# Two exponentials of the same scores, in place of one and a copy

### What is the reference?

```python
x = x + xattn0(layernorm(x), ctx_768, ..., mask)    # mask: True is attended
x = x + xattn1(layernorm(x), ctx_768, ...)          # no mask

q = (x @ Wq).reshape(b, n, 16, 64).transpose(0, 2, 1, 3)
k, v = ...                                          # from context, likewise
attn = softmax(q @ k^T * 64 ** -0.5)
out = attn @ v  ->  reshape to rows of 1024  ->  @ Wo + bo
```

### Which lines change?

Ph is now the f16 result of an exponential of the scores in PSUM, where it was a copy of P32, and it is issued ahead of the fp32 exponential. It waits for scores g and for the output products of g-2, and the fp32 exponential waits for it. Pl waits for the fp32 exponential. In the loop both exponentials of g+2 are issued ahead of ScalarE's copies of step g, where one stood on either side of them.

```diff
@@ act_exp
-            act.wait_ge(t.sem("scores"), g + 1)
+            act.wait_ge(t.sem("p_high"), g + 1)
             if g >= 2:
                 act.wait_ge(t.sem("p_low"), g - 1)
             nc.scalar.activation(P32[0:n, at], PS[0:n, at], ACT.Exp).then_inc(t.sem("exp"), 1)
@@ act_high
-            act.wait_ge(t.sem("exp"), g + 1)
+            act.wait_ge(t.sem("scores"), g + 1)
             if g >= 2:
                 act.wait_ge(t.sem("out"), g - 1)
-            nc.scalar.activation(Ph[0:n, at], P32[0:n, at], ACT.Copy).then_inc(t.sem("p_high"), 1)
+            nc.scalar.activation(Ph[0:n, at], PS[0:n, at], ACT.Exp).then_inc(t.sem("p_high"), 1)
@@ act_attention
             for g in range(2):
+                act_high(act, t, g)
                 act_exp(act, t, g)
-                act_high(act, t, g)
             for g in range(B * t.n):
                 if g + 2 < B * t.n:
+                    act_high(act, t, g + 2)
                     act_exp(act, t, g + 2)
                 for e in t.events[g]:
                     if e[0] in ("head", "rows"):
                         act_misc(act, t, e)
-                if g + 2 < B * t.n:
-                    act_high(act, t, g + 2)
@@ dve_low
-            dve.wait_ge(t.sem("p_high"), g + 1)
+            dve.wait_ge(t.sem("exp"), g + 1)
```

### What did one profiled run look like?

The page is one execution under the profiler, slowest core; times in us unless marked ns, Lnnn a source line. Parts: engine busy times, 40 slices in busy tenths (PEclk is TensorE's granted clock), DMA queues, the critical chain, the costliest instruction groups (busy, mean ns, idle before and its releaser), DMA issues.

```text
span 739.1 us, 13450 instructions
## 1 busy us (share of the span) xinstructions
PE 617.7 (84%) x5565; PEld 392.2 (53%) x5565; DVE 535.8 (72%) x817; ACT 410.7 (56%) x503; POOL 78.7 (11%) x84
## 2 busy tenths in 40 slices
PE   3596899899697638798999999999999999346997
PEld 3242566576475433265666666665656676223332
DVE  4566978873435756689898888989898752465997
ACT  1353788786102404465767777676767882512553
POOL 2706700000000000000000000000000000820121
PEclk9798999999868658899999999999999999755999
DMA  9304200001400000000000000000000004400000
GB/s 230 49 1 120 73 1 3 1 2 35 110 3 0 1 0 0 0 2 2 1 2 1 2 2 1 2 2 1 2 1 2 2 2 126 131 1 0 2 0 15
DMA packets 25686, 17.21 MB, mean 23 GB/s; under 512 B 14084, under 2 KB 23556, under 8 KB 25604
## 3 DMA queue, kind: packets, MB, share of 16 engines
q1 hardware_dynamic: 25621, 16.30, 8.6%
HBM read 16.02 MB, written 0.26 MB: 22 GB/s over the span
## 4 chain that ended last, share of the span: by engine, by line
PE 59%; DVE 27%; issue 5%; ACT 4%; POOL 2%; DMA 1%; SPq 0%; DVEq 0%; ACTq 0%
DVE Pl L505 6%; PE PS L336 6%; PE PS L337 6%; PE PS L338 6%; PE PS L312 6%; PE PS L351 5%; PE PS L355 4%; PE PS L353 4%; PE PS L806 4%; PE PS L390 3%; DVE mx L513 3%; DVE Qh L518 2%; PE PS L326 2%; DVE rows L691 2%; DVE Ql L1293 1%
## 5 line engine op out<-in xcount | busy, mean ns | idle before, releaser
L505 DVE TENSOR_TENSOR Pl<-pool,Ph 128x1024 f16<-128x1024 f32 (+1 forms) x136 | 167.5, 1232 | 33.8 <-ACT Ph L463 33.1
L513 DVE TENSOR_REDUCE mx<-PS 128x1 f32<-128x401 f32 (+1 forms) x272 | 152.8, 580 | 39.4 <-PE PS L312 36.2
L454 ACT ACTIVATE pool<-PS 128x1024 f32<-128x1024 f32 (+1 forms) x136 | 139.0, 1022 | 65.6 <-PE PS L338 63.7
L463 ACT ACTIVATE Ph<-pool 128x1024 f16<-128x1024 f32 (+1 forms) x136 | 143.7, 1056 | 44.0 <-PE PS L355 42.9
L351 PE MATMUL PS<-ctxNh,Ph 128*128 128x97 f16 (+1 forms) x1088 | 157.1, 206 | 8.4 <-DVE pool L549 5.9
L355 PE MATMUL PS<-ctxNh,Pl 128*128 128x97 f16 (+1 forms) x1088 | 156.8, 207 | 0.0
L353 PE MATMUL PS<-ctxNl,Ph 128*128 128x96 f16 (+1 forms) x1088 | 156.4, 205 | 0.0
L351 PEld LDWEIGHTS PS<-ctxNh,Ph 128*128 128x128 f16 (+1 forms) x1088 | 105.8, 97 | 28.5 <-ACT Ph L463 10.5
L353 PEld LDWEIGHTS PS<-ctxNl,Ph 128*128 128x128 f16 (+1 forms) x1088 | 105.6, 97 | 12.9
L336 PE MATMUL PS<-Qh,ctxTh 104*128 104x512 f16 (+3 forms) x272 | 105.7, 389 | 2.8 <-DVE Qh L518 2.8
L355 PEld LDWEIGHTS PS<-ctxNh,Pl 128*128 128x128 f16 (+1 forms) x1088 | 105.6, 97 | 0.0
(11 more groups left out here) (247 smaller groups left out, 821.7 us busy)
## 6 DMA issues: line engine op xcount, KB each, us to landing
pool<-in_ctx_dram SPq DMA_DIRECT2D x8, 432.0 KB, 3.7
ctxTh<-in_L_ffn_w_dram SPq DMA_DIRECT2D x12, 256.0 KB, 5.4
pool<-in_ctx_dram SPq DMA_DIRECT2D x8, 144.0 KB
pool<-in_L_xattn_Wq_dram SPq DMA_DIRECT2D x2, 512.0 KB, 4.5
pool<-in_L_xattn_Wo_dram SPq DMA_DIRECT2D x2, 512.0 KB, 9.3
ctxTl<-in_L_ffn_w_dram SPq DMA_DIRECT2D x4, 256.0 KB, 6.0
pool<-in_L_xattn_Wkv_dram SPq DMA_DIRECT2D x2, 384.0 KB, 8.7
ch<-in_ch_dram SPq DMA_DIRECT2D x1, 552.0 KB, 7.8
```

The source lines that it names most:

```text
L454: nc.scalar.activation(P32[0:n, at], PS[0:n, at], ACT.Exp).then_inc(t.sem("exp"), 1)
L463: nc.scalar.activation(Ph[0:n, at], P32[0:n, at], ACT.Copy).then_inc(t.sem("p_high"), 1)
L505: nc.vector.tensor_tensor(Pl[0:n, at], P32[0:n, at], Ph[0:n, at], ALU.subtract).then_inc(t.sem("p_low"), 1)
L513: nc.vector.tensor_reduce(mx[:, b % 2, k:k + 1], o[:, 0:t.slices[k % t.ns][1]], X, ALU.max)\
```

### How long did it take before?

| | before |
|---|---|
| time, median of 3 runs | 741.57 us (739.84 to 742.95) |
| profiled execution, its time | 740.95 us |
| its span in the profile | 739.1 us |
| TensorE matmul busy | 617.7 us (84%) |
| VectorE busy | 535.8 us (72%) |
| ScalarE busy | 410.7 us (56%) |
| exponential into P32 (L454) | 136 x 1022 ns, 139.0 us |
| copy into Ph (L463) | 136 x 1056 ns, 143.7 us |
| difference into Pl (L505) | 136 x 1232 ns, 167.5 us |
| TensorE busy, 340 to 605 us (layer 1) | 255.67 of 265 us |
| TensorE busy, 92 to 178 us (layer 0) | 80.60 of 86 us |

### Faster or slower?

Change in run time: +8.2%.

| | before | after |
|---|---|---|
| time, median | 741.66 us (739.84 to 742.95, 4 runs) | 803.29 us (798.02 to 805.31, 4 runs) |
| ratio | | 1.082 (95% interval 1.077 to 1.088) |
| profiled execution: time, span | 740.95, 739.1 us | 802.95, 801.1 us |
| layer 0, first to last fp32 exponential | 106.7 us | 150.1 us |
| layer 1, first to last fp32 exponential | 302.5 us | 318.9 us |

The kernel is slower by 61.6 us. The last two rows are worked out from the starts of L454 in the two timelines (67.26 to 173.98 and 310.98 to 613.51 us before, 70.34 to 220.47 and 357.47 to 676.36 us after). The two attentions hold 43.4 + 16.4 = 59.8 us of it. L505 and L513 of before are L504 and L512 now.

The account below looks back on a forecast made before the run. TensorE was taken to set the pace inside the two cross-attentions. The sum was 741.6 + 26 (short attention) + 16 (long attention) + 5 (plain steps) = 788 us; predicted 787 us, 80% range 765 to 805.

Parts of the forecast that it names:

- stalls of 1.5 and 0.9 us: Long attention: the next step's second maximum waits for a bank ScalarE must still copy; seven sequences give 16 us.
- delays of plain steps: Steps without ScalarE copies: exponentials fit within 2.7 to 2.9 us; smaller delays, most in the last sequence, 5 us.
- 26 us predicted: Short attention: two steps with row and context copies in each of eight sequences, 1.6 x 16 = 26 us.
- a loop of 5.1 us: Short attention: exponentials 2.1, copies 1.45, maximum 0.17, output and transposes 1.25, plus 0.26 us, where 3.5 us was before.
- The way to the other side: f16 copy no longer delayed by ScalarE's copies: some 0.7 us back in 14 steps, kernel at 732 us; faster 4%.

### Why was the prediction right, and which term was too small?

**What the change costs by itself.** The prediction said that a second exponential in place of the copy costs nothing, since ScalarE is not the limit and 1.02 us is no more than 1.06 us. Right: with the exponential from PSUM alone, in the old order, the kernel took 741.88 us against 742.77 us before.

**Where the loss would come from.** It said that both exponentials of g+2 now wait for output g, that ScalarE's copies of transposed rows and context chunks stand behind them, and that TensorE's next block maximum then waits for one of the two spare PSUM banks. Right, and this is the main cause: with the copies moved ahead of the exponentials, and nothing else changed, the kernel took 749.21 us instead of 803.29 us. The block maxima had waited 36.5 us on TensorE for these copies; before the change, and with the copies ahead again, they waited for none. Moving the copies behind the f16 copy in the kernel before, with no second exponential, brought such waits in and cost 12.5 us.

The steps below are measured on TensorE, from the last output product of one to that of the next.

**Layer 1.** Predicted: stalls of 1.5 and 0.9 us in each of seven sequences, 16 us, and 5 us for delays of plain steps, most of them in the last sequence. Measured: 16.4 us in the layer. The stalls are there, and in size close to the forecast: the two steps that follow a row copy grew from 2.85 to 4.27 us and from 3.28 to 4.09 us, 2.2 us a sequence. But only six sequences have them, some 13 us. The seventh has no block maxima and so no such wait. The other 3 us came mostly there: its steps went from 2.34 us to 2.34 and 2.43 us in turn, one at its start from 2.75 to 3.77 us, and one at its end from 1.42 to 2.43 us. With the copies moved ahead these steps stayed as long, and the layer was still 3.4 us longer than before, so they don't wait for the bank. They belong to the 5 us and not to the 16: that the 16 us was met to 0.4 us is in part luck, since one sequence too many stood in it. Plain steps in the sequences with maxima stayed at 2.68 and 2.86 us, as predicted.

**Layer 0.** Here the size was off: 26 us predicted, 43.4 us measured. Two parts of the term are to blame.

- The steps. Predicted was a loop of 5.1 us in two steps of each sequence, 1.6 us over the old 3.5 us, so 3.2 us a sequence. The terms listed for that loop add up to 5.23 us, which would have given 28 us. In sequences at full clock these two steps went from 3.50 and 3.39 us to 5.39 and 5.29 us, 1.9 us each. The step behind them, which follows context copies and no row copy, was left out of the sum; TensorE waited 1.43 us in it for the context copy, and it went from 4.13 to 4.58 us. The fourth step went from 3.40 to 3.17 us. Together that is 4.0 us a sequence. The prediction had the second maximum as the one that waits, behind all copies. In layer 0 it was the first, behind the row copy, and the second half of the scores, behind it in TensorE's order, became part of the loop. With full clock throughout (the kernel with extra matmuls, next point) the layer was 30.2 us longer than before, 136.9 against 106.7 us.
- The clock. It wasn't in the sum at all. At the bank waits TensorE idled, and its granted clock, 1.00 in this layer of the kernel before, was 0.79 to 0.84 between 127 and 200 us. Six extra matmuls in each of 21 steps of the layer, ahead of the place of the waits, removed none of them. They brought the clock back to 1.00 and took the kernel from 803.29 to 789.69 us, so 13.6 us were the clock. The forecast of 787 us was 16 us short of the measured time, and the clock is most of that.

**The way to the other side.** It was that the f16 copy, freed from standing behind ScalarE's other copies, would let the output matmuls start earlier (732 us). A part of it is in the trace: the weight loads of the output products waited 10.5 us for Ph before and 5.0 us after, and the fourth step above is 0.2 us shorter. Against the bank waits it is small. The output also needs the residual Pl, and that waits for the fp32 exponential, which now comes last. Even with the copies first the kernel was 6.4 us slower than before; there the fp32 exponential runs behind the output matmuls of two steps back and no longer beside them. That this is what costs the 6.4 us is argued, not shown: the two exponentials kept their place behind the output in that kernel.

### What carries over to other kernels?

When instructions change places on an in-order engine, ask of each that is pushed back which buffer it frees, and who writes that buffer next. Here two small copies (0.59 us, and a pair of 0.9 us) were moved behind two long instructions that wait for the engine that needed their banks. That made a loop between the two engines: putting the copies first again gave back 54 of the 62 us, while the new instructions themselves cost nothing. Small jobs that free a shared bank go ahead of long ones that wait.

A stall on TensorE may cost more than its length, as the 13.6 us of lower clock show here: price the idle time, then ask whether its clock holds.

### What did the runs show of the hardware that was not expected?

More matmuls made a kernel faster: 126 matmuls of 512 columns, with results that are overwritten, took it from 803.29 to 789.69 us, with a granted clock of 1.00 in place of 0.79 to 0.84.

An exponential of 128 x 1024 from PSUM into f16 took 1024 ns, the one into fp32 1024 ns as well, and the copy of the same size from SBUF into f16 1056 ns. Reading the scores in PSUM a second time, while TensorE wrote the other buffer, slowed no matmul: the score matmuls took 385 to 389 ns in the mean with and without it, and the kernel with that change alone was at 0.998 of before (0.996 to 1.001).
